# Last layer: softmax sums through a folded chunk and one all-ones matmul; third layer: two finishing steps of VectorE at another place

## The edit

Last layer: VectorE folds the four chunk sums of `EA` to one (`fold`); one matmul with `ones` sums it over the partitions and writes the sums to 128 partitions. The four one-row matmuls, ScalarE's copy to `SB` and the matmul with `pick` go. The sums matmul of unit u-1 stands behind the second part of its weighing, and the reciprocal (`invert`) is taken one unit earlier than before, into one of two buffers. The projection's result lies in PSUM bank 3 and no longer in `TR`. Third layer: `heads` stands ahead of the tile's `least` and `limit` and not behind the two removals, and `add` stands in the middle of tile 6's step and not near the end of tile 5's.

```diff
@@ POOL, add_exponentials
-                    stand(pool, S("summed3"), u)
+                    stand(pool, S("sums_spread3"), u)
@@ PE
-                def sums(u, up):
-                    stand(pe, S("sums_out3"), u + PRIME)
-                    stand(pe, S("joined3"), u + 1)
-                    for m in range(4):
-                        mm = pe.matmul(PS[QUAD * m:QUAD * m + 1, 3, 0:UNIT], ones[0:CK, 0:1], EA[:, m, :],
-                                       start=True, stop=True)
-                    mm.then_inc(S("summed3"), 1)
-                def sums_spread(u):
-                    pe.wait_ge(S("sums_out3"), u + 1 + PRIME)
-                    pe.matmul(TR[:, 0, 0:UNIT], pick[:, :], SB, start=True, stop=True)\
+                def sums(u):
+                    pe.wait_ge(S("joined3"), u + 1)
+                    pe.matmul(TR[:, 0, 0:UNIT], ones[0:CK, :], EA[:, 0, :], start=True, stop=True)\
                       .then_inc(S("sums_spread3"), 1)
...
                         scores(2)
                         scores(3)
-                        if not first:
-                            sums(u - 1, (s - 1) % 2)
...
-                    if not second:
-                        sums_spread(u - 2)
                     part(1)
+                    if not first:
+                        sums(u - 1)
@@ ACT
                     exps(u, s % 2, 2)
-                    if not first:
-                        sums_out()
                     if not first and not last:
-                        act.wait_ge(S("joined3"), u)
+                        act.wait_ge(S("all_added3"), u)
                     copies(range(8, chunks))
@@ DVE, last layer
+                def fold(cnt, u):
+                    stand(dve, S("all_added3"), u + 1)
+                    dve.wait_ge(chain, cnt.mark(dve.tensor_tensor(EA[:, 0:2, :], EA[:, 0:2, :], EA[:, 2:4, :], ALU.add)))
+                    dve.tensor_tensor(EA[:, 0, :], EA[:, 0, :], EA[:, 1, :], ALU.add).then_inc(S("joined3"), 1)
...
                     column_max(cnt, u)
+                    if not first:
+                        fold(cnt, u - 1)
                     shift(u, s % 2, 0)
                     shift(u, s % 2, 1)
                     if not second:
-                        output(cnt, u - 2, i, (s - 2) // 2, s % 2)
+                        output(u - 2, i, (s - 2) // 2, s % 2)
+                    if not first:
+                        invert(u - 1, (s - 1) % 2)
                     shift(u, s % 2, 2)
@@ DVE, third layer
-                    elif tail and j == 5:
-                        between = [None, None, lambda: add(b - 1, i, (k // NT + 1) % 2)]
+                    elif tail and j == 6:
+                        between = [lambda: add(b - 1, i, (k // NT + 1) % 2), None, None]
...
                     if begin:
                         dc = largest(SMALL, c, 0, S("pairs_made2"), g + 2)
+                    if between[2]:
+                        between[2]()
                     if end:
...
                         da = remove(large, a, 0, da)
                         dc = remove(SMALL, c, 0, dc)
-                    if between[2]:
-                        between[2]()
```

More of the change, by code:

```diff
@@ L289, in megakernel @@
         DG = sb("DG", [PAIR, 4, PAIR])
-        pick = sb("pick", [128, 128])
-        RB = XNT[:, 0:T]
+        RB = [SUB[:, i, :] for i in range(2)]
         EA = mats[0:CK, 0:4 * UNIT].rearrange("p (c n) -> p c n", c=4)
-        SB = SUB[:, 2, :]
         pm = sb("pm", [PAIR, 2])
@@ L560, in _ @@
             pool.sem_inc(S("out_made3"), 2 * PRIME)
-            pool.sem_inc(S("sums_out3"), PRIME)
             link(pool.memset(ident[:, :], 0.0))
@@ L573, in _ @@
             link(pool.memset(none[:, :], 0.0))
[L574 to L577, removed]
             link(pool.memset(stack[:, :], 0.0))
@@ L1062, in weigh, with project @@
                         mm.then_inc(S("weighed3"), 1)
-                def sums(u, up):
-                    stand(pe, S("sums_out3"), u + PRIME)
-                    stand(pe, S("joined3"), u + 1)
-                    for m in range(4):
-                        mm = pe.matmul(PS[QUAD * m:QUAD * m + 1, 3, 0:UNIT], ones[0:CK, 0:1], EA[:, m, :],
-                                       start=True, stop=True)
-                    mm.then_inc(S("summed3"), 1)
-                def sums_spread(u):
-                    pe.wait_ge(S("sums_out3"), u + 1 + PRIME)
-                    pe.matmul(TR[:, 0, 0:UNIT], pick[:, :], SB, start=True, stop=True)\
+                def sums(u):
+                    pe.wait_ge(S("joined3"), u + 1)
+                    pe.matmul(TR[:, 0, 0:UNIT], ones[0:CK, :], EA[:, 0, :], start=True, stop=True)\
                       .then_inc(S("sums_spread3"), 1)
-                def project(bank=0, halves=False):
-                    y = TR[0:HQ + NQ, bank, 128:256]
+                def project(halves=False):
+                    y = PS[0:HQ + NQ, 3, 0:D]
                     for h in range(NH):
@@ L1108, in scores @@
                             score(ring, c, ((s + 1) // 2) % 2, (s + 1) % 2, skip)
-                    second = first or isinstance(u, int) and u == 1
                     part(0)
@@ L1122, in slot @@
                         scores(3)
-                        if not first:
-                            sums(u - 1, (s - 1) % 2)
                     if drain:
                         pe.wait_ge(S("tail3"), NB - 2 + PRIME)
-                    if not second:
-                        sums_spread(u - 2)
                     part(1)
+                    if not first:
+                        sums(u - 1)
                     if drain:
[L1131 to L1138, removed]
+                        part(2)
+                        project(True)
                         return
@@ L1706, in slot @@
                     first = isinstance(u, int) and u == 0
[L1708 to L1715, removed]
-                        sums_out()
-                        return
                     def copies(cs):
@@ L1766, in unit_act @@
                 ring = Ring((NB // 2 - 1) * turn + n0, n0)
-                for s in range(2, 5):
+                for s in range(2, 4):
                     slot(ring, NB // 2 - 1, s)
@@ L2182, in shift, with invert, output, add @@
                     ins.then_inc(S("shifted3"), 1)
-                def output(cnt, u, pair, half, up, whole=False):
+                def fold(cnt, u):
+                    stand(dve, S("all_added3"), u + 1)
+                    dve.wait_ge(chain, cnt.mark(dve.tensor_tensor(EA[:, 0:2, :], EA[:, 0:2, :], EA[:, 2:4, :], ALU.add)))
+                    dve.tensor_tensor(EA[:, 0, :], EA[:, 0, :], EA[:, 1, :], ALU.add).then_inc(S("joined3"), 1)
+                def invert(u, up):
+                    stand(dve, S("sums_spread3"), u + 1)
+                    if not (isinstance(u, int) and u < 2):
+                        stand(dve, out_made, u - 1 + 2 * PRIME)
+                    dve.reciprocal(RB[up], TR[:, 0, 0:UNIT]).then_inc(S("inverted3"), 1)
+                def output(u, pair, half, up):
                     o = (PO, PM)[up][:, 0:UNIT]
-                    dve.wait_ge(S("sums_spread3"), u + 1)
                     stand(dve, S("y_ready3"), pair + PRIME)
-                    dve.wait_ge(chain, cnt.mark(dve.reciprocal(RB, TR[:, 0, 0:UNIT])))
-                    if whole:
-                        dve.wait_ge(S("weighed3"), UNITS + WEIGHED)
+                    stand(dve, S("inverted3"), u + 1)
+                    stand(dve, S("weighed3"), u + 1 + WEIGHED)
                     dve.tensor_tensor(QB[:, 8 * up:8 * up + 8, half, 0:NQ], o.rearrange("p (h q) -> p h q", q=NQ),
-                                      RB.rearrange("p (h q) -> p h q", q=NQ), ALU.mult).then_inc(out_made, 1)
-                def add(cnt, pair, bank=0):
+                                      RB[up].rearrange("p (h q) -> p h q", q=NQ), ALU.mult).then_inc(out_made, 1)
+                def add(pair):
                     dve.wait_ge(S("y_ready3"), pair + 1 + PRIME)
                     xb = X[:, bass.ds(pair, 1), :].rearrange("p a d -> p (a d)")
-                    dve.tensor_tensor(xb, TR[0:ROWS, bank, 128:256], xb, ALU.add).then_inc(S("tail3"), 2)
+                    dve.tensor_tensor(xb, PS[0:ROWS, 3, 0:D], xb, ALU.add).then_inc(S("tail3"), 2)
                 def slot(cnt, ring, i, s):
@@ L2214, in slot @@
                     if drain:
-                        output(cnt, u - 2, i, 1, s % 2)
-                        output(cnt, u - 1, i, 1, (s - 1) % 2, True)
-                        add(cnt, i, 1)
+                        fold(cnt, u - 1)
+                        output(u - 2, i, 1, s % 2)
+                        invert(u - 1, (s - 1) % 2)
+                        output(u - 1, i, 1, (s - 1) % 2)
+                        add(i)
                         return
                     column_max(cnt, u)
+                    if not first:
+                        fold(cnt, u - 1)
                     shift(u, s % 2, 0)
```

(4 more changed lines are left out.)

## What the kernel has to compute

```python
def _L3_xattn_ref(x, latents, ...):          # x: the context (8, 1500, 128), latents: (8, 56, 128)
    xn, latn = _layernorm(x, ...), _layernorm(latents, ...)
    q = latn @ Wq                            # 16 heads of 64
    k, v = split(concatenate([xn, latn], axis=1) @ Wkv)      # 1556 keys and values
    weight = softmax(einsum('bhld,bhnd->bhln', q * scale, k * scale))
    return einsum('bhln,bhnd->bhld', weight, v) @ Wo
```

## Baseline

| | us |
|---|---|
| time, median of 3 runs | 1892.15 (1891.13 to 1893.76) |
| profiled execution, its own time | 1888.77 |
| its span | 1887.1 |
| busy: TensorE matmul (PE) | 1706.1 (90%) |
| busy: VectorE (DVE) | 1392.4 (74%) |
| busy: ScalarE (ACT) | 1032.0 (55%) |
| busy: GpSimd (POOL) | 687.5 (36%) |

### One profiled run, no edit

How to read it: one execution, slowest core, us unless ns; L and a number is a source line. 1 busy time by engine, 2 the same in 40 slices (tenths; PEclk the granted TensorE clock), 3 DMA queues, 4 the chain that set the end, 5 groups by cost and what they waited for, 6 DMA issues and landing times.

```text
span 1887.1 us, 31033 instructions
## 1 busy us (share of the span) xinstructions
PE 1706.1 (90%) x11584; PEld 991.3 (53%) x11584; DVE 1392.4 (74%) x2345; ACT 1032.0 (55%) x1518; POOL 687.5 (36%) x324
## 2 busy tenths in 40 slices
PE   4999999989999998698888889898889899999998
PEld 3666666646666666354444444454456444444443
DVE  3666666356555632899999999999964688787886
ACT  4556666556666652455555455555553655555552
POOL 3000031035244201476667666666711132222221
PEclk9999999999999998799999999999978999999999
DMA  3100125011111201001102021020110000000000
GB/s 109 50 34 34 40 76 127 18 50 64 69 50 55 79 18 53 22 11 62 63 9 72 1 71 61 12 72 1 55 60 23 1 33 33 33 33 22 31 13 5
DMA packets 24144, 81.47 MB, mean 43 GB/s; under 512 B 3717, under 2 KB 10935, under 8 KB 24001
## 3 DMA queue, kind: packets, MB, share of 16 engines
q1 hardware_dynamic: 20976, 71.94, 11.2%
q0 software_dynamic: 3024, 7.60, 1.5%
HBM read 60.86 MB, written 18.66 MB: 42 GB/s over the span
## 4 chain that ended last, share of the span: by engine, by line
PE 53%; DVE 21%; issue 13%; POOL 6%; ACT 5%; SPq 0%; DMA 0%; DVEq 0%; POOLq 0%; ACTq 0%
PE TR L905 9%; PE PS L889 7%; PE PS L1021 6%; DVE m L2283 5%; PE PO L923 4%; POOL ST L728 3%; PE PM L1057 3%; POOL ST L732 3%; PE PS L853 3%; DVE VV L2287 3%; DVE ACC L2287 2%; PE PO L1057 2%; DVE ST L2014 2%; PE TR L1467 2%; PE TR L817 2%
## 5 line engine op out<-in xcount | busy, mean ns | idle before, releaser
L728 POOL TENSOR_SCALAR ST<-ST,limit 128x1500 f32<-128x1500 f32 x54 | 219.5, 4065 | 201.9 <-DVE limit L2347 201.9
L817 PE MATMUL TR<-ones,ident 128*128 128x448 f32 x434 | 198.2, 588 | 39.3 <-DVE VV L2319 32.0
L905 PEld LDWEIGHTS TR<-ident,ST 112*125 112x125 f32 x1536 | 191.1, 188 | 60.7 <-issue 58.8
L905 PE MATMUL TR<-ident,ST 112*125 112x112 f32 x1536 | 220.2, 279 | 0.7 <-ACT ST L1610 0.7
L1610 ACT ACTIVATE ST<-TR 125x448 f32<-125x448 f32 x256 | 138.6, 542 | 149.2 <-PE TR L905 149.2
L1689 ACT ACTIVATE ST<-PS 125x448 f32<-125x448 f32 (+1 forms) x208 | 112.6, 543 | 165.7 <-PE PS L1021 161.5
L2283 DVE MAX8 m<-VV 128x8 f32<-128x750 f32 x224 | 203.0, 928 | 0.1
L1601 ACT ACTIVATE ST<-ST,least_r 112x1500 f32<-112x1500 f32 x128 | 196.7, 1537 | 5.9 <-DVE least_r L2014 5.8
L732 POOL TENSOR_TENSOR ST<-ST 128x1500 f32<-128x1500 f32 x54 | 181.7, 3365 | 15.1 <-POOL ST L728 14.8
L600 POOL TENSOR_TENSOR QP<-ACC,hm 128x672 f32<-128x672 f32 x15 | 19.6, 1306 | 445.9 <-PE PS L889 343.9
L1021 PE MATMUL PS<-QP,KTT 128*125 128x448 f32 (+1 forms) x416 | 173.0, 552 | 4.2 <-ACT ST L1689 3.4
(11 more groups left out here) (349 smaller groups left out, 3123.0 us busy)
## 6 DMA issues: line engine op xcount, KB each, us to landing
NAT<-in_ctx SPq DMA_DIRECT2D x20, 750.0 KB
CT<-ctx_transposed SPq DMA_DIRECT2D x12, 750.0 KB, 10.8
ctx_transposed<-CT SPq DMA_DIRECT2D x8, 750.0 KB, 3.4
ctx_normal<-NAT SPq DMA_DIRECT2D x8, 750.0 KB
NAT<-ctx_normal SPq DMA_DIRECT2D x8, 750.0 KB
ctx_transposed<-QB SPq DMA_DIRECT2D x8, 750.0 KB, 9.7
KTT<-ctx_transposed SPq DMA_DIRECT2D x8, 750.0 KB, 4.2
VV<-ctx_normal SPq DMA_DIRECT2D x8, 750.0 KB
```

Source lines behind the costliest of these rows:

```text
L728: pool.tensor_scalar(P[:, k % 2, :], SC[:, k % 2, :], limit[:, k % 2:k % 2 + 1], None, ALU.is_ge).then_inc(S("reached"), 1)
L817: pe.matmul(o, ident[:, :], ones[:, 0:1].to_broadcast([128, T]), start=True, stop=True)
L905: mm = pe.transpose(TR[0:CK, (k + r) % 2, m * PAIR:(m + 1) * PAIR], RP[0:PAIR, k % RING, c * CK:(c + 1) * CK], ident[0:PAIR, 0:PAIR])
```

## A guess before measuring

The prediction took TensorE to bound the last layer and VectorE the third: 1892.15 - 12 (last layer) + 0.4 (drain) - 11.5 (third layer's add) = 1869 us, 8 in 10 between 1863 and 1882.

## On the chip

Faster: a run takes 1.6% less time than it did.

| | before | after |
|---|---|---|
| time, median of 4 runs, us | 1892.04 (1891.13 to 1893.76) | 1861.56 (1860.04 to 1862.77) |
| ratio, 95% interval | | 0.9836 (0.9822 to 0.9851) |
| profiled execution, its own time and span, us | 1888.77 and 1887.1 | 1861.68 and 1860.0 |
| busy: PE, DVE, ACT, POOL, us | 1706.1, 1392.4, 1032.0, 687.5 | 1677.5, 1409.4, 1024.4, 692.9 |

The account below looks back on a forecast made before the run.

Parts of the forecast that it names:

- The add's wait: Third layer: VectorE's add of the finished batch waits 12.9 us in six batches for TensorE; moved later, 11.5 us come out.
- The multiplication: Third layer: the earlier `heads` holds back one tile's limit by under 2 us per batch, inside GpSimd's idle time.
- the last layer, forecast at 11.6 us: Last layer: 12 us less in its units, 0.4 us back in the drain.
- TensorE's gain per unit: Last layer: without the four one-row sums, each of 15 units from the second on loses about 0.87 us, 13.0 us.
- VectorE's slack: Last layer: 1.70 us of folds fit into VectorE's waits, by only a few tenths, so 12 us is taken.
- The drain: Last layer's drain: the fold lies on the path and gives 0.4 us back.

## Review

### Why the prediction was right or wrong

The main cause of the measured 30.5 us is the third layer, and there two moves of equal rank. Its loop, from the first MAX8 to the last `least`, got 23.2 us shorter by the two profiles: six waits of VectorE before the add of a finished batch are gone, 12.9 us in all, and seven calls of one multiplication (`heads`) fell from 1.92 to 0.38 us, 10.8 us in all. With only the add moved the kernel took 1878.31 us against 1890.85 us; with only the multiplication moved it took 1882.74 us. The last layer's part alone gave 5.2 us (1885.66 us).

**The add's wait: right, with some luck in the number.** The prediction took 11.5 us for it, since VectorE pauses at no other place in that stage and the new place lies behind the end of TensorE's matmul. The waits are gone from the loop, and with this move alone the kernel was 12.5 us faster. Its loop, though, took 10.7 us less than in the kernel with the last layer's part alone, whose third layer is as before (619.2 against 629.9 us). Another 2.9 us lay in the unchanged feed-forward behind it (89.1 against 92.0 us, at a mean granted clock of 0.91 against 0.85), for which the forecast had no term.

**The multiplication: the step that failed.** The prediction said of the earlier `heads` only that it holds back one tile's limit by under 2 us, inside GpSimd's idle time, and so put its effect on the time at nothing. It took the length of the instruction as fixed. The 1.92 us were mostly waiting: the multiplication reads two tensors from SBUF, and stood until GpSimd's TENSOR_SCALAR let go. Moved 0.9 us ahead, to 0.7 us behind GpSimd's start, it took 2.83 us and the kernel 1899.68 us; moved some 7 us back, into GpSimd's pause, it took 0.38 us and the kernel 1883.15 us against 1892.07 us. In both slow places it ended 3.5 us after GpSimd's start. The Trainium skill, page "SBUF — State Buffer", section "SBUF: two separate sides", has the rule: VectorE and GpSimd share one pair of ports as an exclusive lock, and a VectorE instruction with two SBUF inputs needs it against a GpSimd instruction that reads SBUF. This case's trace agrees: the multiplication, with two inputs in SBUF, waited, and MAX8 and MATCH_REPLACE8, with one large input, kept their 0.93 us beside the same TENSOR_SCALAR (the 191 calls of MAX8 on `VV` between 850 and 1400 us took 0.92 to 0.94 us). The trace of before had it in sight: seven calls at 1.92 us, and the eighth, with GpSimd at rest, at 0.39 us. That is 10.8 us missing from the sum, more than the 7.4 us by which the forecast was off: the last layer, forecast at 11.6 us and measured at 6.8 us by its stages, took 4.8 us of it back.

**TensorE's gain per unit: right in kind, too small.** It was set at 0.87 us, the time of the four one-row sums (0.86 us by the rows it names). In the units with a projection, where TensorE's wait for VectorE before the spread maxima is 0.30 us before and after, a unit lost 1.05 us (27.32 to 26.27 us). The matmul that stays takes 0.75 us where the old one took 0.85 us, and the four score matmuls ahead of it hold TensorE for 1.50 us where they held it for 1.60 us (from 1702.95 to 1704.45 us after, from 1728.26 to 1729.86 us before).

**VectorE's slack: too large.** The prediction held that 1.70 us of folds fit in, as 1.0 us of it falls into the wait for the spread maxima and the rest comes out of a wait of 2.23 us, and took 12 us for the layer. The wait did go to 0.26 us. But it was also the time in which GpSimd used the shared ports undisturbed. With the wait gone, GpSimd's addition and copies meet VectorE's maxima: two of these took 3.58 us in place of 2.2 us, TensorE waited 1.04 us in place of 0.30 us, and a unit of 23.83 us came down to 23.77 us only. The units lost 8.5 us together. When GpSimd's copies were left out, these units fell to 23.06 us and the layer's units from 358.1 to 355.3 us, so the copies cost 2.8 us. In units of 23.06 us TensorE still waits 0.59 us, 0.3 us more than before the change; the overlap with the addition is the likely cause, and the folds themselves are the rival that no run set apart.

**The drain: right direction, too small.** The drain is what follows the last unit's spread maxima, where the fold lies on the path. 0.4 us was taken for it, 1.7 us was measured. The fold comes behind GpSimd's addition there, and TensorE, which has the sums ahead of its last ten weighing matmuls, waits 4.05 us for it. After that wait its granted clock was 0.75 from 1840.2 to 1847.0 us, and ten matmuls took 5.24 us where ten of the same shape took 4.12 us at a clock of 1.00. The windows of the kernel after (busy us of PE, PEld, DVE, ACT and POOL, then the clock, the DMA share and GB/s):

```profile
1826.00:1836.00 10.00, 10.00 (x27) 4.47 (x25) 6.54 (x5) 5.66 (x5) 4.96 (x2) 1.00 0.00 0
...
1840.20:1847.00 6.80, 6.74 (x13) 2.83 (x14) 3.50 (x3) 0.00 (x0) 0.00 (x0) 0.75 0.00 0
```

**The parts together.** The parts run by themselves gave 5.2 + 8.1 + 12.5 = 25.8 us, each with an interval of 2.4 to 3.2 us to either side, and the whole gave 30.5 us. All three were taken against one base of 1890.85 us, the whole against 1892.04 us; this difference of 1.2 us enters the sum three times and would by itself make 3.6 of the missing 4.7 us. What is left is inside the intervals. By stages the parts do add up. In the profiles the loop took 629.9 us with the third layer as before, 619.2 us with either move alone and 608.4 us with both: 21.5 us. The feed-forward gave 2.8 us, the last layer's units 8.5 us, and its drain took 1.7 us: 21.5 + 2.8 + 8.5 - 1.7 = 31.1 us, beside the 30.5 us of the medians.

### What to carry to other kernels

Compare the durations of one instruction over all its calls before taking its length as given: one call of 0.39 us among seven of 1.92 us told that the length was a wait inside the instruction, which no list of waits shows. Where VectorE and GpSimd both work from SBUF, place VectorE's two-input instructions where GpSimd waits. An idle gap on one engine may be what lets another one use a shared port, so before filling a gap look who works in it.

### What the runs showed of the hardware

- A VectorE multiplication of 128x224 with two SBUF inputs took 0.38 us by itself, and 1.92 or 2.83 us when it started 1.57 or 0.67 us after a GpSimd TENSOR_SCALAR of 128x1500. It ended 3.5 us after GpSimd's start in both cases, so by these numbers (3.5 less 0.38 us, an estimate) the multiplication could begin some 3.1 us after that start, though the profile gives the GpSimd instruction 4.06 us.
- The waiting goes both ways: GpSimd's copy of 128x56 took 0.22 us in VectorE's pause and 1.09 us beside VectorE's maximum of 125x896, and GpSimd's addition of 56x448 took 1.12 us in the drain and 1.92 us beside such a maximum.
- In the unchanged feed-forward between the two layers TensorE's mean granted clock was 0.91 with the whole change and with the add alone moved (89.2 and 89.1 us for the stretch), and 0.85 in four kernels whose add is in its old place (the last layer's part alone, and the three with only `heads` moved; 92.0 to 92.1 us). The profile of before had 0.87 and 90.0 us, and the changed kernel without GpSimd's copies 0.93 and 87.4 us. Windows of the kernel after, and of the one with the last layer's part alone:

```profile
1373.30:1462.50 89.20, 82.82 (x407) 52.41 (x406) 32.31 (x113) 43.87 (x75) 8.66 (x9) 0.91 0.13 44
```

```profile
1394.90:1486.90 92.00, 84.42 (x373) 52.71 (x373) 32.28 (x112) 42.18 (x72) 8.60 (x9) 0.85 0.13 42
```

These 2.8 us came with the move of the add and are part of the measured gain. Each is one profiled execution of its kernel, and why the clock differs was not tried.
